# First retention phase: short GpSimd additions between indirect transfers, and the gathers at the head of a step

**Profile.** How to read it: one execution, slowest core, us unless ns; L and a number is a source line. 1 busy time by engine, 2 the same in 40 slices (tenths; PEclk the granted TensorE clock), 3 DMA queues, 4 the chain that set the end, 5 groups by cost and what they waited for, 6 DMA issues and landing times. The chain is left out here.

```text
span 2207.0 us, 56983 instructions
## 1 busy us (share of the span) xinstructions
PE 1970.8 (89%) x19420; PEld 1468.8 (67%) x19420; DVE 1468.6 (67%) x4270; ACT 1339.9 (61%) x2844; POOL 1067.4 (48%) x1133
## 2 busy tenths in 40 slices
PE   5988888878788599999999949999999799999997
PEld 2554554545455377777777736777777499999997
DVE  3887777877778422222322247999999578888877
ACT  3766565655656222222222238989999488998885
POOL 4577666666766660000000067777776023333334
PEclk9999999999999699999999969999999799999999
DMA  2122112121211255555555523111111011111111
GB/s 78 55 60 65 52 58 59 56 62 53 65 51 41 88 165 165 157 161 159 157 163 161 163 65 127 43 38 40 42 40 31 6 30 40 41 40 48 41 45 35
DMA packets 101867, 168.12 MB, mean 76 GB/s; under 512 B 19714, under 2 KB 50699, under 8 KB 101620
## 3 DMA queue, kind: packets, MB, share of 16 engines
q1 hardware_dynamic: 70900, 87.99, 14.3%
q0 software_dynamic: 30848, 78.56, 11.8%
HBM read 121.45 MB, written 45.02 MB: 75 GB/s over the span
## 5 line engine op out<-in xcount | busy, mean ns | idle before, releaser
L1304 DVE TENSOR_SCALAR b_hT<-b_hbank,b_w 128x512 f32<-128x512 f32 (+1 forms) x156 | 105.7, 678 | 367.5 <-PE b_hbank L1248 367.4
L348 POOL DMA_INDIRECT sent<-a_xn_mid,a_pos_cur x256 | 250.0, 977 | 172.5 <-ACT a_z L629 70.1
L1278 ACT ACTIVATE b_hT<-b_hbank,b_w 128x512 f32<-128x512 f32 (+1 forms) x156 | 98.2, 630 | 322.8 <-PE b_hbank L1248 322.8
L1478 POOL DMA_INDIRECT c_rows<-done,c_cur_pos x256 | 244.3, 954 | 76.7 <-issue 76.4
L1258 PE MATMUL b_bank<-b_w,b_hT 128*128 128x128 f32 x2160 | 254.2, 275 | 2.0 <-DVE b_hT L1304 2.0
L1258 PEld LDWEIGHTS b_bank<-b_w,b_hT 128*128 128x128 f32 x2160 | 247.5, 192 | 2.3 <-DVE b_hT L1304 2.2
L1248 PE MATMUL b_hbank<-b_xT,b_w 128*128 128x512 f32 (+1 forms) x624 | 246.9, 539 | 1.3 <-DMA b_w<-pack_dram 1.3
L1224 POOL DMA_DIRECT2D done<-b_y x78 | 42.3, 542 | 423.6 <-DVE b_y L1312 405.5
L1248 PEld LDWEIGHTS b_hbank<-b_xT,b_w 128*128 128x128 f32 x624 | 113.3, 192 | 88.0 <-issue 83.1
L1857 DVE TENSOR_TENSOR c_masked<-c_bank,c_decay 128x512 f32<-128x512 f32 x256 | 162.5, 677 | 6.2 <-PE c_bank L1586 5.4
L333 POOL DMA_INDIRECT a_rows<-table_dram,a_cur_ids x128 | 149.4, 1167 | 34.8 <-issue 34.6
(11 more groups left out here) (256 smaller groups left out, 4521.1 us busy)
## 6 DMA issues: line engine op xcount, KB each, us to landing
b_w<-pack_dram SPq DMA_DIRECT2D x78, 258.0 KB, 2.7
b_w<-pack_dram SPq DMA_DIRECT2D x78, 256.0 KB, 2.8
b_x<-sent SPq DMA_DIRECT2D x57, 256.0 KB, 2.7
done<-b_y POOLq DMA_DIRECT2D x57, 256.0 KB, 2.3
d_b_all<-b_rows SPq DMA_DIRECT2D x32, 256.0 KB, 3.5
out_dram<-h_all SPq DMA_DIRECT2D x32, 256.0 KB, 2.3
b_b<-pack_dram SPq DMA_DIRECT2D x78, 64.0 KB, 1.9
tv<-tv_dram SPq DMA_DIRECT2D x1, 4736.0 KB
```

What stands on the lines that cost most here:

```text
L348: pool.indirect_dma_start(out=sent_d, out_offset=bass.IndirectOffsetOnAxis(ap=pos_cur[:, g.par, b, k:k + 1], axis=0), in_=xn_mid[:, g.par, ...
L1478: pool.indirect_dma_start(out=rows[:, g.par, b, k, :], out_offset=None, in_=done_d, in_offset=bass.IndirectOffsetOnAxis(ap=cur_pos[:, g.pa ...
```

**Starting point.**

| what | value |
|---|---|
| time before, median of three | 2211.32 us |
| profiled execution: its time | 2208.69 us |
| its span, mean granted TensorE clock | 2207.0 us, 0.959 |
| busy over the span: PE, DVE, ACT, POOL | 89%, 67%, 61%, 48% |
| stretch 60 to 400 us, within this phase, PE busy | 287.86 of 340 us |
| the same, DVE | 269.53 us |
| the same, POOL | 228.98 us |
| the same, ACT | 211.26 us |

**Task.**

```python
h = _L0_tok_ref(x, L0_tok_conv_w)          # out[b,t] = sum_k table_k[ids[b, t+k-1]]
h = h + _L0_attn_ref(_layernorm(h), ...)   # below
h = h + _L0_ffn_ref(_layernorm(h), ...)    # top 2 of 8 experts
h = h + _L1_attn_ref(_layernorm(h), ...)
h = h + _L1_ffn_ref(_layernorm(h), ...)

def _L0_attn_ref(X, Wq, Wk, Wv, gn_weight, gn_bias):
    q = xpos(X @ Wq)
    k = group_norm(xpos(X @ Wk), gn_weight, gn_bias, 8)
    v = X @ Wv
    q, k, v = (a.reshape(B, S, 8, 16).transpose(0, 2, 1, 3) for a in (q, k, v))
    q = q * sigmoid(q)
    scores = jnp.einsum('bhsd,bhtd->bhst', q, k)
    out = jnp.einsum('bhst,bhtd->bhsd', scores * decay_matrix(S), v)
    return relu(out.transpose(0, 2, 1, 3).reshape(B, S, Dm) + X)
```

**Modification.** Between two indirect transfers there now stands either an addition of a 128x128 tile to itself on GpSimd (`space_out`, on a spare part of the tile `tv`, which is loaded in a later phase) or one of the two sums. The waits for ScalarE's events and the semaphore raises behind them are gone. In a step the gathers come first, then the scatters 2 to 6, the q sum, scatter 7, the k sum, and the scatters 0 and 1 of the next group. Counts of two semaphores change with the additions that raise them.

```diff
@@ def gather(g):
-                pool.wait_ge(ids_ready, g.n + 1)
+                pool.wait_ge(ids_step, g.n * (GB + 1) + 1)
...
                 for b in range(GB):
-                    if b == 2 and g.is_past(2):
-                        pool.wait_ge(kv_ready, g.n * 4 - 5)
-                        pool.sem_inc(pool_step)
+                    space_out(spare[:, 1, :], ids_step, g.n * (GB + 1) + (b + 2))
                     pool.indirect_dma_start(
...
-            def scatter(s, g, parts):
+            def scatter(g, parts):
...
                 for i in parts:
                     b, k = divmod(i, 2)
-                    if i in (2, 4, 6):
-                        scatter_behind(s, g, i)
+                    if 0 < i < 2 * GB - 1:
+                        space_out(spare[:, 0, :], pos_step, g.n * (2 * GB - 1) + i)
                     pool.indirect_dma_start(
...
-            def scatter_behind(s, g, i):
-
-                if i == 2:
-                    done, n, most = ksq_ready, g.n + 4, NG
-                elif i == 4:
-                    done, n, most = z_copied, g.n * 2 + 6, NG * 2
-                else:
-                    done, n, most = kv_ready, g.n * 4 + 17, NG * 4
-                pool.wait_ge(done, min(n, most) if s.is_edge() else n)
-                pool.sem_inc(pool_step)
+            def space_out(x, step, n):
+
+                pool.wait_ge(step, n)
+                pool.tensor_tensor(x, x, x, ALU.add).then_inc(step, 1)
...
             def step(s):
+                if g := s.at(3):
+                    gather(g)
                 if g := s.at(-3):
-                    scatter(s, g, range(2, 2 * GB))
+                    scatter(g, range(2, 2 * GB - 1))
                 if g := s.at(1):
                     q_sum(g)
-                if g := s.at(3):
-                    gather(g)
+                if g := s.at(-3):
+                    scatter(g, range(2 * GB - 1, 2 * GB))
                 if g := s.at(1):
                     k_sum(g)
                 if g := s.at(-2):
-                    scatter(s, g, range(0, 2))
+                    scatter(g, range(0, 2))
```

More of the change, by code:

```diff
@@ L120, in retention_phase @@
 def retention_phase(nc, h_all, w_all, pos_all, routing, sent_d, ids_d, table_d, wq_d, wqs_d, wkkv_d,
-                    gn_w_d, gn_b_d, tabs_d, tabs_c_d, gate_w_d, gate_c_d, slot_c_d):
+                    gn_w_d, gn_b_d, tabs_d, tabs_c_d, gate_w_d, gate_c_d, slot_c_d, spare):
     with ExitStack() as ctx:
@@ L230, in retention_phase @@
         ids_loaded = sem("ids_loaded")
-        pool_step = sem("pool_step")
+        prepared = sem("prepared")
         loaded = sem("loaded")
         consts = sem("consts")
-        ids_ready = sem("ids_ready")
+        ids_step = sem("ids_step")
         tok_made = sem("tok_made")
@@ L284, in retention_phase @@
         kept = sem("kept")
-        pos_kept = sem("pos_kept")
+        pos_step = sem("pos_step")
         weights_step = sem("weights_step")
@@ L319, in take_ids @@
                 pool.tensor_copy(cur_ids[:, g.par * GB:(g.par + 1) * GB],
-                                 ids[:, bass.ds(g.n * GB, GB)]).then_inc(ids_ready, 1)
+                                 ids[:, bass.ds(g.n * GB, GB)]).then_inc(ids_step, 1)
             def gather(g):
                 p = g.par
-                pool.wait_ge(ids_ready, g.n + 1)
+                pool.wait_ge(ids_step, g.n * (GB + 1) + 1)
                 if g.is_past(2):
@@ L342, in scatter @@
                     pool.tensor_copy(pos_all[:, bass.ds(g.n * GB, GB), :],
-                                     pos_cur[:, g.par, :, :]).then_inc(pos_kept, 1)
+                                     pos_cur[:, g.par, :, :]).then_inc(pos_step, 1)
                 for i in parts:
                     b, k = divmod(i, 2)
-                    if i in (2, 4, 6):
-                        scatter_behind(s, g, i)
+                    if 0 < i < 2 * GB - 1:
+                        space_out(spare[:, 0, :], pos_step, g.n * (2 * GB - 1) + i)
                     pool.indirect_dma_start(
@@ L385, in step @@
                 if g := s.at(-2):
-                    scatter(s, g, range(0, 2))
-            pool.memset(ids[:, NB:], 0).then_inc(pool_step, 1)
+                    scatter(g, range(0, 2))
+            pool.memset(ids[:, NB:], 0).then_inc(prepared, 1)
+            pool.memset(spare, 0.0).then_inc(prepared, 1)
             pool.wait_ge(ids_loaded, 16)
-            pool.wait_ge(pool_step, 1)
+            pool.wait_ge(prepared, 2)
             take_ids(Group(0, 0, 0))
@@ L394, in _ @@
                 pool.wait_ge(scattered[i], (NG // 2) * (2 * GB) * 16)
-            pool.wait_ge(pos_kept, NG)
+            pool.wait_ge(pos_step, NG * (2 * GB - 1))
         @block.tensor
@@ L903, in place_tokens @@
                 if g.is_past(2):
-                    dve.wait_ge(pos_kept, g.n - 1)
+                    dve.wait_ge(pos_step, g.n * (2 * GB - 1) - (4 * GB - 3))
                     dve.wait_ge(scattered[g.par], g.turn * (2 * GB * 16))
@@ L2963, in build @@
                        routed.enter_context(nc.sbuf_tensor("ident_b", [P, P], F32)))
+            spare = tv[:, 0:2, :]
             retention_phase(nc, h_all, w_all, pos_all, routing, sent, a["ids"].bitcast(U32), a["table"], a["wq"],
                             a["wqs"], a["wkkv"], a["gn_w"], a["gn_b"], a["tabs"], a["tabs_c"], a["gate_w"],
-                            a["gate_c"], a["slot_c"])
+                            a["gate_c"], a["slot_c"], spare)
             experts_phase(nc, pos_all, routing, sent, done, a["pack"])
```

**Forecast.** GpSimd was to become the bound: 21.6 us of work plus 0.3 us for collisions makes 21.9 us per step, 1.0 us less, over about 28 full steps 28 us. Expected 2183 us, between 2155 and 2208.

**After the run.** Slower: a run takes 0.82% more time than it did.

| | before | after |
|---|---|---|
| median time, ten runs each | 2212.84 us | 2231.23 us |
| lowest to highest | 2209.07 to 2218.67 us | 2219.73 to 2238.2 us |
| span of the profiled execution | 2207.0 us | 2231.5 us |
| GpSimd busy, 60 to 400 us | 228.98 of 340 us | 281.65 of 340 us |

The ratio is 1.0082, with a 95% interval from 1.0064 to 1.0101: the kernel is slower by about 18 us, where 28 us less was forecast. The time lies above the stated range of 2155 to 2208 us.

The account below looks back on a forecast made before the run.

Parts of the forecast that it names:

- nothing but GpSimd's own work would be left: First retention's steady loop: with the old waits cut, GpSimd becomes the bound, at 21.9 us per step.
- nearly without idle time: GpSimd in the first retention's steady loop: work of 21.6 us in a step of 21.9 us.
- the sum, 21.6 us: GpSimd's work per step: scatters and gathers 12.5 us, gaps 2.0, two sums 2.55, two copies 0.4, ten additions 4.1.
- 0.3 us for collisions: Added per step for additions and VectorE operations that hold each other up, making 21.9 us.
- One step of 22.88 us: Steady loop before the change, from one scatter to the same place in the next step; the basis of the gain.
- forecast gain of 1.0 us: Per step of the first retention: 21.9 us, 1.0 us less than before, over about 28 full steps 28 us.
- The waits of the scatters for ScalarE: Third pair of scatters waiting for ScalarE's last copy of z, 70.1 us over the stretch; the change should remove it.
- of TensorE for gathers: TensorE's token matmul waiting for the four gathers, 73.3 us; issuing gathers at the step's head should remove it.
- The chain through k: K sum, k square, k scale and next k projection: about 20 us per step by estimate, shorter than GpSimd's work.
- The rival that was named: Additions above 0.41 us or VectorE collisions: full GpSimd needs 23.9 us per step, about 2240 us; chance of slower 0.12.

**Why the prediction was wrong.**

**The main cause.** The kernel got slower by 18 us (2231.23 against 2212.84 us) because the new order and the additions let a step's scatters end late, and ScalarE's second layer norm cannot overwrite its two buffers of normalised tokens before the scatters of two groups back have read them. Its wait for scatters went from 6.5 to 113.1 us over the kernel, and the mean step of the loop from 22.55 to 23.31 us, which over 24 steps is 18.2 us. With the loop written out four steps at a time and four buffers in place of two that wait vanished and the kernel took 2214.33 us, 1.0012 of before (0.9998 to 1.0026); the same loop with two buffers took 2228.59 us.

**The step that failed first: that nothing but GpSimd's own work would be left.** The prediction followed the scatters as senders, and asked what they wait for. It did not ask who waits for them. The wait for the scatters in front of the second layer norm stood in the code. The changed kernel closes a new ring there, a chain of waits that comes back to its start after two steps: one pass of GpSimd's work from the k sum to the last scatter (21.3 us), that scatter's issue and landing (2.4 us), then the chain through ScalarE, TensorE and VectorE to the next rotated k (22.9 us), 46.65 us for two steps. The prediction's GpSimd "nearly without idle time" was not what ran: it waited 42.6 us for the rotated k in 15 steps from 60 to 690 us. That the ring holds GpSimd's pass only once in two steps is shown by additions of 128x4 in place of 128x128 with two buffers: the short steps fell by about 2.1 us (22.4 to 20.3), the long ones hardly (24.4 to 24.3), and the kernel took 2200.42 us. Inside the ring one collision decides how long it is: in all ten steps above 24 us, out of 24, a short operation of VectorE ahead of the rotation of k took 1.18 to 1.62 us in place of 0.16 to 0.34 us, until GpSimd's q sum beside it ended; the other 14 steps have no such stall and a mean of 22.46 us. The stall is not new (20 of 24 steps had one of 1.25 to 1.42 us before), but in the ring it moves the next k sum. This is read from the trace; what moving the q sum would be worth is not shown.

**The second: GpSimd's work was too small in the sum, 21.6 us, with 0.3 us for collisions.** With the ring cut by four buffers GpSimd ran its steady steps without a wait, and a step took 22.62 us. The structure of the sum held, its terms did not: a scatter took 1.11 us and not 0.98, an addition 0.434 and not 0.41, a gather 1.04 and not 1.17. The mean gather of before held the collisions with VectorE's rotation of k; with the new order a scatter or an addition stands there, and the prediction gave the scatters the mean of a place without collisions. The sum also left out the end of the phase, where GpSimd has only scatters left: one scatter with its addition takes 1.59 us there and not 1.27 us, and the stretch from the last k sum to the next phase took 5.1 us more.

**The third: the step of before was read once.** One step of 22.88 us was taken for all; over 24 steps the mean was 22.55 us. Together the second and third slips, 0.7 and 0.3 us per step, are the whole forecast gain of 1.0 us: even without the new ring the change would have won nothing.

**What held.** The waits of the scatters for ScalarE (70.1 us from 60 to 690 us for the copy of z) and of TensorE for gathers (73.3 us) did go. The chain through k, put at about 20 us per step without a sum of its own, did not hold the kernel above that: with four buffers and additions of 128x4 the mean step was 20.36 us, mostly GpSimd's own 20.0 us, and the kernel took 2149.3 us, 0.973 of before (0.9704 to 0.9755). The rival that was named, a GpSimd filled by longer additions, had the right sign by the wrong way: the additions did take 0.46 us, but a step took 23.31 us and not its 23.9 us, and GpSimd was waiting in it.

**What the other explanations are worth.** The alternation of short and long steps is not the loop's turn: with four steps in the loop's body it stayed, at 2228.59 us. The order alone is not the remedy: with the gathers back behind the scatters, additions kept, the step fell to 22.64 us, but the start of the pipeline took 12.2 us longer, and the kernel took 2226.43 us. TensorE's granted clock, 0.50 behind its idle time of 7.06 us, adds 1.6 us to the long step, as a part of the ring, but steps of 22.5 us had the same slow matmuls; with four buffers the mean clock of the loop was lower (0.90 against 0.92) and the kernel faster. Left open: what moves the kernel from the steps of 22.3 to 22.5 us, which it ran from 199.87 to 289.22 us, into the long and short ones. The trace shows what sets them apart, VectorE's stall beside the q sum, and the first long step behind them also had more slow matmuls than the ones before; no run tried either.

**What to carry to other kernels.**

When transfers are moved later in a step or spaced out, look for every engine that waits for their landing, the one that refills their source buffers above all: a wait of 6.5 us in the old profile can be the next bound. Count how often an engine's work stands in a ring and how many steps the ring spans; time taken off that engine is worth only that share, until another buffer cuts the ring. Read a step's length as the mean of many, and when a neighbour's slow place moves, move its collisions with it in the sum. A short operation that stalls beside a long one on another engine is worth a look when steps of two lengths alternate.

**What the hardware showed that was not expected.**

An indirect transfer's issue on GpSimd is held up by VectorE's rotation of k, a product of two operands in SBUF: with four buffers the scatter that began at 329.51 us, beside a rotation of 1.21 us begun at 329.37 us, took 1.93 us, the next one 0.99 us. In the kernel before a gather that began at 305.79 us, beside a rotation begun at 305.65 us, took 1.89 us. An addition of 128x128 took 1.45 us beside a rotation (at 331.21 us in the changed kernel), and mostly 0.41 us elsewhere. It goes the other way too: a small operation of VectorE's second layer norm, a shift of 128x4, that began at 355.39 us in the changed kernel, beside a sum of 128x512 on GpSimd from 355.70 us, took 1.62 us, and 0.18 us at 328.62 us with no sum beside it. The Trainium skill ("SBUF — State Buffer", section "Who interferes with whom") says that a VectorE instruction with two SBUF inputs contends with a GpSimd instruction that reads SBUF; for the addition the trace agrees with its 1.45 us. The same section takes such a product to leave the writing of descriptors free, as an inference; here the issue of a scatter, which also reads its offsets from SBUF, took 1.93 us beside one, so such a product does hold it up, and the measurement decides. Which part of the issue waits, the trace does not show.
